# A vision tower's product-key FFN taken over rows of 256 tokens instead of image by image

## The edit

The FFN runs over the 12672 tokens as one row, in steps of 256 tokens on 128 partitions: 50 steps, of which the last begins 128 tokens early so as to be full. The attention stage writes each image to a new DRAM tensor `tokens`; `h` is given back before the FFN. Each step loads its tokens twice (`hx` for the norm, `hr` for the sum) and stores `hr` to `out`; the stores after the FFN are gone. There are four groups of 32 tokens and eight units of 16. `act_in`, `idx`, `part` and `sc` have two buffers; the score and index bank `WK` is one instead of two, and the small products have four banks of their own. TensorE takes the projection of step `n - 1` in two halves ahead of units 0 and 1 of step `n`, and mixes the scores of step `n + 2` and the inner products of `n + 1` between units 2 to 7. The projection holds `act_in` and streams `w_up`, so its result needs no transpose. Normalising moves to ScalarE. In the small products the loop over `c` is the innermost, so that they alternate between partitions 0 to 63 and 64 to 127. The index columns of `n + 1` are turned after unit 7, ahead of the last three inner products.

```diff
-def build_attention(nc, B, attw_in, h, ident):
+def build_attention(nc, B, attw_in, h, ident, tokens):
...
+            for n in range(B):
+                upto(sp, added, n, 1)
+                to = tokens[n * W:n * W + W, :]
+                sp.dma_start(to[2:first, :], h[:, n, 0, :]).then_inc(tokens_stored, 16)
+                sp.dma_start(to[first:W, :], h[0:W - first, n, 1, :]).then_inc(tokens_stored, 16)
+                for slot, row in ((C - 2, 1), (C - 1, 0)):
+                    sp.dma_start(to[row:row + 1, :], h[slot:slot + 1, n, 1, :]).then_inc(tokens_stored, 16)
...
-TG = 36
-GROUPS = ((0, 32), (32, 64), (64, C))
+TP = 128
+STEP = 2 * TP
+TG = 32
+GROUPS = TP // TG
...
+            load_x(0)
+            load_x(1)
+            for n in range(NS):
+                load_r(n)
+                if n + 2 < NS:
+                    load_x(n + 2)
+                if n:
+                    store(n - 1)
...
+            def weights(n, u):
+                g, slot = u // 2, u % 2
                 upto(pe, hot_done, n, g + 1)
                 upto(pe, hotp_done[g], n, 3)
...
-                        for c in range(2):
-                            for pt in range(3):
...
+                for t in range(UNIT):
+                    tt = slot * UNIT + t
+                    for pt in range(3):
+                        for c in range(2):
+                            mm = nc.tensor.matmul(AA[slot][c][:, t * NP:t * NP + NP], hot[64 * c:64 * c + 64, g % 2, :, tt],
+                                                  hotp[64 * c:64 * c + 64, g % 2, pt, :, tt],
+                                                  start=(pt == 0), stop=(pt == 2))
...
+                for k in range(NP):
+                    mm = nc.tensor.matmul(OT[:, c * DIM:c * DIM + DIM], act_in[:, par, k, c * TP:c * TP + TP], wu[:, k, :],
+                                          start=(k == 0), stop=(k == NP - 1))
...
+            for n, pair, par, has1, has2, behind in steps(pe):
+                for u in range(UNITS):
+                    if behind and u < 2:
+                        project(n - 1, 1 - par, u)
+                    weights(n, u)
+                    if has2:
+                        if u == 2:
+                            turn_z(n + 2)
+                        elif 3 <= u < 7:
+                            scores(n + 2, par, u - 3)
+                    if has1 and u == UNITS - 1:
+                        turn_cols(n + 1, n + 2 if has2 else n + 1)
+                    if has1 and u >= 2:
+                        first = (0, 2, 5, 8, 10, 13, 16)
+                        inner(n + 1, 1 - par, range(first[u - 2], first[u - 1]))
...
-                    mm.then_inc(out_ready.sem, 1)
-                    upto(pe, out_taken, n, 1)
-                    for c in range(2):
-                        mm = nc.tensor.transpose(BK[0:C, c * 128:c * 128 + 128], outT[:, c * C:c * C + C], ident[:])
...
+                if has2:
+                    act.wait_ge(hx_loaded[par], pair * 16 + 32)
+                    normalise(n + 2, par)
+                    copy_z(n + 2, par)
+                if has1:
+                    if behind:
+                        upto(act, out_ready, n - 1, 1)
+                        act.sem_inc(spare, 1)
+                    relu(n + 1, 1 - par, range(0, 12))
+                    exps(n + 1)
+                    relu(n + 1, 1 - par, range(12, NP // 2))
```

More of the change, by code:

```diff
@@ L1170, in build_ffn @@
     R = SEG * TK
[L1171 to L1175, removed]
+    T = B * W
+    NS = -(-T // STEP)
+    NS += NS % 2
+    at = [min(STEP * n, T - STEP) for n in range(NS)]
+    rows = lambda dram, n: dram[at[n]:at[n] + STEP, :].rearrange("(c p) d -> p c d", c=2)
     with ExitStack() as ctx:
@@ L1193, in build_ffn @@
[L1193 to L1203, removed]
@@ L1318, in _, with turn_z @@
         @block.tensor
         def _(pe):
-            def scores(fr, par):
-                ps = free(pe, fr, "z")
+            def turn_z(fr):
+                if not isinstance(fr, int) or fr >= 2:
+                    upto(pe, idx_taken, fr - 2, 1)
+                elif fr == 1:
+                    upto(pe, s_taken, 0, 4)
                 upto(pe, z_done, fr, 1)
                 for c in range(2):
[L1324 to L1331, removed]
@@ L1335, in turn_cols @@
+            def turn_cols(fr, behind):
+                upto(pe, s_taken, behind, 4)
                 upto(pe, cols_done, fr, 1)
                 for k in range(3):
[L1337 to L1343, removed]
+                    mm = nc.tensor.transpose(WK[:, k * TP:k * TP + TP], cols[:, k, :], ident[:])
+                mm.then_inc(idx_ready.sem, 1)
@@ new lines, in _ @@
+            best_keys(0, 0)
+            met(0)
+            key_numbers(0, 0, segs)
+            pair_up(0)
+            for stage in (best_pairs, pair_numbers, ranks):
+                stage(0)
+            numbers_at_ranks(0, 0)
+            add_up(0, 0)
+            places(0)
+            split_cols(0, 0)
+            hot_cols(0, 0, 0)
+            hot_cols(0, 0, 1)
+            hot_rows(0, 0, 0)
+            assert n_step[0] == dve_step.per, n_step
+            for n, pair, par, has1, has2, behind in steps(dve):
+                fr, other = n + 1, 1 - par
+                if has2:
+                    dve.wait_ge(hx_loaded[par], pair * 16 + 32)
+                    statistics(n + 2, par)
+                hot_rows(n, par, 1)
+                if has1:
+                    best_keys(fr, other)
+                weigh(n, par, 0)
+                hot_cols(n, par, 2)
+                if has1:
+                    met(fr)
+                    key_numbers(fr, other, segs[:16])
+                weigh(n, par, 1)
+                hot_rows(n, par, 2)
+                if behind:
+                    dve.wait_ge(hr_loaded[other], pair * 16 + 16 * par)
+                    add_back(n - 1, other)
+                if has1:
+                    key_numbers(fr, other, segs[16:])
+                    pair_up(fr)
+                weigh(n, par, 2)
+                hot_cols(n, par, 3)
+                if has1:
+                    best_pairs(fr)
+                weigh(n, par, 3)
+                hot_rows(n, par, 3)
+                if has2:
+                    copy_scores(n + 2, par, 0)
+                if has1:
```

512 lines of the change are left out of this document (271 added, 241 removed).

## The program it belongs to

```python
h = tower(x)                                  # 64 images, 197 tokens of 128, 4 layers
h = concatenate([cls_tok, h], axis=1)         # 198 tokens
h = h + attention(layernorm(h))               # top-k of phases, per head
h = h + ffn(layernorm(h))                     # the part that changes

def ffn(x):                                   # product keys: 8 heads, 64 + 64 keys, 8 of 4096 values
    q = (x @ Wq + bq).reshape(-1, 8, 128)
    s1, s2 = einsum(q[..., :64], keys[:, 0]), einsum(q[..., 64:], keys[:, 1])
    s1t, i1 = top_k(s1, 8);  s2t, i2 = top_k(s2, 8)
    scores, best = top_k((s1t[..., :, None] + s2t[..., None, :]).reshape(-1, 8, 64), 8)
    indices = take(i1 * 64 + i2, best)        # 8 per head and token
    vals = relu(einsum(x, w_down[indices])) * softmax(scores)
    return einsum(vals, w_up[indices])        # 64 rows of w_up per token
```

## The kernel as it stood

| | us |
|---|---|
| median of 3 runs | 11114.34 (11099.82 to 11156.61) |
| the profiled execution | 11131.57 |
| its span, first to last instruction | 11129.7 |
| VectorE busy | 7817.8 (70%) |
| TensorE busy | 8355.6 (75%) |
| GpSimd busy | 3313.1 (30%) |
| ScalarE busy | 3211.1 (29%) |

### Its profile

How to read it: one execution, slowest core, us unless ns; L and a number is a source line. 1 busy time by engine, 2 the same in 40 slices (tenths; PEclk the granted TensorE clock), 3 DMA queues, 4 the chain that set the end, 5 groups by cost and what they waited for, 6 DMA issues and landing times. The chain is left out here.

```text
span 11129.7 us, 231365 instructions
## 1 busy us (share of the span) xinstructions
PE 8355.6 (75%) x80373; PEld 6346.6 (57%) x80373; DVE 7817.8 (70%) x28721; ACT 3211.1 (29%) x6909; POOL 3313.1 (30%) x2904
## 2 busy tenths in 40 slices
PE   7777767776777677772777777688888888888883
PEld 7555545554555455552555554577777777777773
DVE  2555545555555455557999998888888888888983
ACT  0333333333333333332444444111111111111110
POOL 0111111111111111113444444344444444444441
PEclk8777767776777677776888888677777777777776
DMA  5333333333222333330000000000000000000000
GB/s 154 36 36 36 36 39 36 36 36 39 34 32 33 39 36 36 36 36 2 1 1 1 1 1 1 21 2 2 2 2 2 2 2 2 2 2 2 2 2 24
DMA packets 308211, 234.82 MB, mean 21 GB/s; under 512 B 34770, under 2 KB 305909, under 8 KB 306904
## 3 DMA queue, kind: packets, MB, share of 16 engines
q1 hardware_dynamic: 307224, 222.91, 14.5%
HBM read 48.28 MB, written 6.49 MB: 5 GB/s over the span
## 5 line engine op out<-in xcount | busy, mean ns | idle before, releaser
L1643 POOL TENSOR_TENSOR f_hotp<-f_hotc,f_part 128x1152 bf16<-128x1152 bf16 x579 | 1610.2, 2812 | 1557.0 <-DVE f_hotc L1555 1529.3
L617 DVE TENSOR_REDUCE negmax<-PAIR 99x4 f32<-99x788 f32 x1088 | 1064.5, 978 | 1191.6 <-PE PAIR L373 1052.2
L373 PE MATMUL PAIR<-ks,qs 96*99 96x198 bf16 x4352 | 815.2, 329 | 673.8 <-DVE negmax L617 565.3
L373 PEld LDWEIGHTS PAIR<-ks,qs 96*99 96x99 bf16 x4352 | 540.4, 167 | 1105.7 <-DVE negmax L617 864.6
L528 ACT ACTIVATE probs<-PAIR 99x792 f32<-99x792 f32 x1024 | 851.0, 831 | 1022.5 <-PE PAIR L383 1021.8
L1385 PE MATMUL f_OT<-f_act,f_wu 128*128 128x198 f32 x4096 | 865.5, 378 | 74.9 <-DVE f_act L1581 74.9
L1364 PE MATMUL f_AA<-f_hotp,f_hot 64*128 64x32 bf16 x19584 | 656.2, 236 | 310.3 <-DVE f_act L1581 257.4
L1385 PEld LDWEIGHTS f_OT<-f_act,f_wu 128*128 128x128 f32 x4096 | 831.8, 223 | 83.2 <-DVE f_act L1581 83.2
L383 PE MATMUL PAIR<-qs,ks 99*99 99x198 bf16 x4096 | 765.6, 329 | 124.9 <-ACT probs L528 107.4
L1364 PEld LDWEIGHTS f_AA<-f_hotp,f_hot 64*128 64x128 bf16 x19584 | 626.4, 161 | 342.0 <-DVE f_act L1581 270.0
L1563 DVE TENSOR_TENSOR f_hot<-f_idx,f_iota 128x4608 bf16<-128x4608 bf16 x193 | 804.5, 4168 | 0.0
(11 more groups left out here) (180 smaller groups left out, 15498.6 us busy)
## 6 DMA issues: line engine op xcount, KB each, us to landing
qs<-parts SPq DMA_DIRECT2D x816, 99.0 KB, 4.4
ks<-parts SPq DMA_DIRECT2D x816, 99.0 KB, 6.0
xbuf<-x_in SPq DMA_DIRECT2D x64, 588.0 KB, 4.4
qs<-mrows SPq DMA_DIRECT2D x272, 9.3 KB
out<-h SPq DMA_DIRECT2D x1, 3168.0 KB
out<-h SPq DMA_DIRECT2D x1, 3104.0 KB
wts<-layer_in SPq DMA_DIRECT2D x4, 772.0 KB, 4.2
f_wd<-wdown_in SPq DMA_DIRECT2D x1, 2048.0 KB, 11.0
```

The source lines that it names most:

```text
L373: mm = nc.tensor.matmul(ps[:, hh, qc * W:qc * W + W], qs[0:STACK, par, 2 * p + hh, j, qc * C:qc * C + C], ks[0:STACK, par, 2 * p + hh, j, ...
L617: V.tensor_reduce(negmax[:, j, :, 2 * p:2 * p + 2].rearrange("p q h -> p h q"), ps[:, :, 0:2 * W].rearrange("p h (q k) -> p h q k", q=2)[: ...
L1643: nc.gpsimd.tensor_tensor(hotp[:, g % 2, pt], hotc[:, g % 2], part[:, pt:pt + 1, t0:t0 + TG].to_broadcast([128, NP, TG]), ALU.mult).then_i ...
```

## Expected

VectorE was taken to bound the FFN, at 89%. With 49 steps of 68.5 us plus 60, 11131.6 + 3416 - 3932.8 - 162.7 + 6 + 12 = 10470 us profiled, about 10455 median; range 10090 to 10800 us.

## Timing with the edit

New time over old: 0.9678, so faster.

| | before | after |
|---|---|---|
| median of 4 runs, us | 11127.33 (11099.82 to 11156.61) | 10772.68 (10732.63 to 10799.5) |
| after / before, 95% interval | | 0.9678 (0.9635 to 0.9721) |
| the profiled execution, us | 11131.57 | 10732.63 (span 10730.5) |

A forecast was written before the change was run, and what follows sets the result against it.

The forecast's parts named there:

- VectorE's list: VectorE's work per FFN step: front 30.7, weighing 10.2, one-hots 14.8 and 3.8; sum 59.5 us, 61.0 with self-waits.
- The queue behind unit 0's wait: TensorE, waiting for GpSimd's group 0 until 14.8 us, then runs unit 0, second projection half, unit 1: until 30.1 us.
- the ends: Outside the 49 full steps: 60 us for last steps and projection, 6 for the final store, 12 for token transfers.
- The alternation: Small products switching between the two row halves on TensorE: cost 0, bounds half or double their cost.
- rival 4: Alternating row halves saves 15.4 ns a small product, 3 us on the path: step 65.5 us, 10324 us; chance 0.05.
- rival 2: TensorE becomes the bound, clock low for 60% of its dense work: step 75 us, 10790 us; chance 0.16.
- Their stride falls from 36 to 32 elements: Element distance in the small products' operands on TensorE: price taken as 0, bounds half or double their cost.
- TensorE's later inner products just keep up with this at full clock: From unit 1 on, VectorE alone sets the pace, 37.4 us to the step's end; TensorE doesn't delay it.
- one cold start of 2.3: Second projection half begins at the lower clock after TensorE idles: 2.3 us extra, once on the step's path.
- TensorE's sum: TensorE's work per step at full clock: small products 23.7, inner 13.9, projection 14.0, scores 3.4, turns 0.9; 55.9 us.
- the loop's jump: Jump back every second step, delaying TensorE's unit 0 by about 2 us in half the steps: +1 us a step.
- the path: One step from index columns written: 30.1 us up to unit 1, then 37.4 us of VectorE work; 67.5 us.

The follow-up runs named there:

- e8: Changed kernel with weight columns 36 elements apart, small products using only one of three bf16 weight parts: 10207.88 us in one execution.
- e5: Changed kernel with both one-hot tiles padded to stride 36 and both projection halves ahead of unit 0: 10418.32 us, 0.9382 of the kernel before.
- e1: Changed kernel with only the small products' old order put back, three parts of one row half, then the other: 10770.34 us, 0.9686 of the kernel before.
- e3: Changed kernel with both the old small-product order and the old stride of 36 elements: 10585.95 us, 0.9517 of the kernel before.
- e2: Changed kernel with the rows of both one-hot tiles padded from 32 to 36 elements, alternation kept: 10590.6 us, 0.9527 of the kernel before.
- e6: Stride 36, projection halves ahead of unit 0, plus two inner products after each unit and first relus ahead of normalising: 10443.74 us, 0.9397 of the kernel before.
- e12: Changed kernel with only the small products' weight tile widened, columns 64 elements (128 bytes) apart: 11444.58 us in one execution.

## Afterwards

### Why the prediction was right or wrong

**Right.** VectorE's list: 59.8 us busy, forecast 59.5, with e8 showing the floor. Two small errors cancel in it: the row one-hots take 14.0 instead of 14.8 us, the front 31.8 instead of 30.7. The queue behind unit 0's wait, with the wait of 4 to 8 us before unit 1: 6.1 us there, and e5 shows that this queue costs. Projection instructions: 64 in 7.31 us at the full clock, 111.5 ns without the last one's tail, forecast 109. The tail of 162.7 us is gone, and the ends come out within 17 us. The alternation costs 0, as taken: e1 and e3. By the packing section of "TensorE: Matmul & The Clock Gate" in the Trainium skill it could have hastened the small products (rival 4); the runs show no such gain, 35.7 ns both ways at 64 bytes and 30.9 both ways at 72.

**Right only as a range.** That the time lies between 10090 and 10800 us is owed to the upper end, which is rival 2's (below), and not to the account behind the forecast. The forecast itself, a step of 64.5 to 71.5 us, was missed.

**Wrong, first: a term mis-sized.** "Their stride falls from 36 to 32 elements; no row shows a stride's price, I take 0 with the same bounds." The price is 4.9 ns a product, 768 x 4.9 = 3.8 us of TensorE a step, and e2 shows 3.5 us of it in the step, over half of the 6.6 us that were missed. The small products' pace was one of the signs that the prediction named for its being wrong.

**Wrong, second: "TensorE's later inner products just keep up with this at full clock".** Full clock was not there. In the step shown, inner products lose (3.62 - 1.89) + (3.73 - 2.84) + (3.53 - 1.89) + (3.46 - 2.84) = 4.9 us to the lower clock, scores 0.85 + 0.09 + 0.95 = 1.9, and one projection half 8.79 - 7.31 = 1.5: 8.3 us, where one cold start of 2.3 was booked. With the 3.8 us above, TensorE's sum goes from 55.9 to 68.0 us, and measured it is 70.4 busy; 1.5 of the missing 2.4 us are the third point below, and 0.9 are not accounted for. Its waits for GpSimd (64.1/20 = 3.2 us) and the loop's jump (28.3/20 = 1.4 us) come on top: 75.0 us, the step. So TensorE and not VectorE sets the pace from unit 1 on, and VectorE waits before units 5, 6 and 7.

The two can be held against the path, in means over 38 steps from the index columns on. GpSimd starts at 5.8 us (forecast 4.0) and unit 1 is weighed from 32.4 (30.1); the rest of the step takes 42.5 (38.4 with the jump). In e2 it is 5.1, 31.2 and 40.1. So of the 6.4 us missed by these means the weights' distance takes 3.6, 1.2 before unit 1 and 2.4 behind it, and 2.8 remain. That these 2.8 us come from the clock is read from the rows, not shown by an experiment: no edit here held the clock up, and e6, which tried, failed. e12, where the same f32 work takes 6.7 us more a step at a lower clock, speaks for it. A rival is left untested: the path has no wait for the one score bank, and in e2 TensorE waits 33.0/21 = 1.6 us a step until VectorE has taken the scores out of it.

```profile
PE f_WK L1369 <- DVE f_sc L1518: 33.0, 21, 2.7
```

**Wrong, third and small: the change between 64-row and 128-row products, "cost 0".** The prediction saw that the small products had begun before the last inner product ended, took that for no cost, and wrote that the trace shows nothing of a drain. But products of one kind overlap too, and by more, so the distance of starts has to be compared. In the kernel before, inner products start 168 ns apart, and the first small one 263 ns after the last of them; after, 312 ns instead of 216. The other way, a dense product starts 166 ns after the last small one, where small ones are 35.7 apart in the mean (the others are medians, all of single starts, 7800 to 9300 us). A change so costs about 0.10 us one way and 0.13 the other. The waits in the code are not the reason: unit 2 follows unit 1 with the same waits and no dense work between, and there the starts are 30 ns apart. There are 14 changes a step, not sixteen, as units 1 and 2 are neighbours; one is hidden in the wait for GpSimd, and the rest come to 6 x 0.10 + 7 x 0.13 = 1.5 us. Rows, type and shape change together here, so which of them costs is open.

**Rival 2** gave T = 75 and 10790 us, and the measurement is 75.1 and 10772.68. Its number is right, its mechanism half: it had 60% of 32.2 us of dense work cold, 19.3 us, and no price for the weights' distance. It was 8.3 us cold, and the rest of its 75 is in the slower small products, in the changes between kinds of products, in TensorE's waits and in the jump.

### What to carry to other kernels

When a tile is repacked, look at the byte distance that each weight load walks: a group of 32 bf16 looks tidier than one of 36 and costs 16% more per small product here, and two or four spare elements take it back. When a forecast lets one engine set the pace and another "just keep up", price the second at the clock that the rows grant around such work, not at the full one; here the margin went to the slower small products and once more to the lower clock. Whether two kinds of products change over for nothing is read from the distance of their starts, not from whether they overlap. Where a queue has a wait whose release comes from another engine, put work that needs nothing from that engine ahead of it: that was 3.7 us a step.

### What the runs showed of the hardware

- The pace of these small products depends on the distance between the columns of their 64 x 128 bf16 weights: 30.2 ns at 68 bytes, 30.5 at 72, 31.2 at 80, 32.2 at 96, but 35.7 at 64 and 47.1 at 128. The Trainium skill, page "SBUF — State Buffer", section on the DMA port swizzle, says that each access which crosses to a new 16-byte line pays. At all six distances each column is on another line, so by that rule alone they would cost alike; the runs show that they don't. The records of the weight loads are not longer at 64 bytes (158 ns in the mean, 161 in e2) and are at 128 (225 ns); how the distance sets the pace is not shown.
- VectorE doesn't get slower by the distance when it writes the same tile: row one-hots take 3.49 us each at 64 bytes (279.48/80), 3.50 at 72 (e2, 293.70/84) and 3.30 at 128 (e12, 224.10/68).
- Between dense f32 products of 128 rows and small bf16 products of 64 rows TensorE loses about 0.1 us at each change: starts are 312 ns apart instead of 216, and 166 instead of 35.7.
- Small products keep their pace at both clock levels (3.61 us in the stretch with clock 0.50, 3.63 in the one with 1.00), and the dense work behind them often begins at the lower one (0.50 from 8074.00 us, 0.51 from 8098.40).
